# Stack fills moved off GpSimd, the order of SyncE's transfers changed, and the last group run in two halves

## The edit

GpSimd no longer fills `k_stack[2]`: ScalarE fills its first half in two pieces and VectorE its second, and ScalarE's fill of `k_stack[1]` is cut in two as well. GpSimd prepares the deviations of group 2 ahead of its loop. SyncE sends the first maximum rows ahead of the keys of group 1; in its loop the keys come first, then the store of an earlier group, and the loads of `x` and the context stand ahead of the maximum rows and the first regrouping. TensorE's filler matmuls become 18 and 12 in place of 8 and 8. After the last chunk each engine has straight code: group 6's hidden products alternate between two banks, all but the first behind the last weighted values, and group 7 runs in two halves of 256 tokens that write to banks of their own, with `x` stored by halves; ScalarE issues two of the last four regrouping transfers. The diff leaves out constants, unchanged context and small renamings.

```diff
...
-            return (ps_a[:], ps_s1[:, 0], ps_s1[:, 1], ps_c[:])[c] if g == NG - 1 else ps_c[:]
-
-        LAST = NC + 2 * CH
+            return ps_a[:] if g == NG - 2 and c % 2 == 1 else ps_c[:]
+        def last_up_bank(half, c):
+            return ((ps_s1[:, 1], ps_a, ps_s2[:, 0], ps_s1[:, 0]),
+                    (ps_a, ps_s2[:, 0], ps_s1[:, 0], ps_c))[half][c][:, 0:HT]
+        def last_down_bank(half):
+            return (ps_s1[:, 1], ps_a)[half][:, 0:HT]
+        def last_transposed_bank(half):
+            return (ps_s1[:, 0], ps_c)[half][:, 0:HT]
...
                 load(out[:, g * PAIRS:(g + 1) * PAIRS], x_all[:, g * PAIRS:(g + 1) * PAIRS], y_out)
+            def store_last(half):
+                sp.wait_ge(y_done, NG + half)
+                tiles = slice(LG * PAIRS + 2 * half, LG * PAIRS + 2 * half + 2)
+                load(out[:, tiles], x_all[:, tiles], y_out)
...
             load_ctx(2)
-            load_keys(1)
             load_x(3)
...
             load_max_rows(0)
+            load_keys(1)
             load_queries(1)
...
-            for i in range(NG + 2):
+            for i in range(NG):
                 if group(i + 2):
                     load_keys(i + 2)
+                if group(i - 3):
+                    store_y(i - 3)
                 if group(i - 1):
...
                     load_queries(i + 2)
-                if group(i + 1):
-                    load_max_rows(i + 1)
-                if group(i):
-                    regroup(i, 0)
-                if group(i - 2):
-                    store_y(i - 2)
                 if group(i + 5):
...
                     load_ctx(i + 5)
-            sp.wait_ge(y_out, 16 * NG)
+                if group(i + 1):
+                    load_max_rows(i + 1)
+                regroup(i, 0)
+            store_y(LG - 2)
+            regroup(LG, 1, range(1))
+            store_y(LG - 1)
+            store_last(0)
+            store_last(1)
+            sp.wait_ge(y_out, 16 * (NG + 1))
...
             inverse_deviation(1, 0)
-            pool.wait_ge(halves_in, 16)
-            for half in range(2):
-                nc.gpsimd.tensor_copy(k_stack[2][:, half * HP:(half + 1) * HP].rearrange("p h (b s) -> p (h b) s", s=S),
-                                      halves_sb[:, 128 + S:128 + 2 * S].unsqueeze(1)
-                                      .broadcast_to([128, HP * 2 * PAIRS, S])).then_inc(k_set[2], 1)
+            inverse_deviation(2, 0)
...
-            for t in range(LAST):
+            for t in range(NC):
                 i, n = t // CH, t % CH
-                if t < NC:
-                    low_probs(t)
-                if t == 0:
-                    inverse_deviation(2, 0)
+                low_probs(t)
                 if group(i + 3) and n == 3:
...
                     inverse_deviation(i - 1, 1)
+            for half in range(2):
+                pool.wait_ge(mv_done[1], PAIRS * LG + 2 * (half + 1))
+                if half == 0:
+                    pool.wait_ge(normed_done[1], LG)
+                nc.gpsimd.tensor_scalar(var_eps[1][:, 2 * half:2 * half + 2], mean_var[1][:, 2 * half:2 * half + 2, 1], EPS,
+                                        None, ALU.add).then_inc(var_done[1], 1)
+                pool.wait_ge(var_done[1], NG + half)
+                nc.gpsimd.tensor_tensor(rstd[1][:, 2 * half:2 * half + 2], var_eps[1][:, 2 * half:2 * half + 2],
+                                        minus_half[:, 0:2], ALU.pow).then_inc(rstd_done[1], 1)
         @block.scalar
...
                 nc.scalar.copy(ffn16[:].rearrange("p j d -> p (j d)"), ps_c[:]).then_inc(ffn16_done, 1)
+            def last_normed_out(half):
+                act.wait_ge(normed_t_ps[1], NG + half)
+                nc.scalar.copy(normed_t[1][:, half * HT:half * HT + HT], last_transposed_bank(half)).then_inc(normed_t_ready[1], 1)
+            def last_hidden(half, c):
+                act.wait_ge(f1_ps, 4 * (LG + half) + c + 1)
+                act.wait_ge(f2_ps, LG)
+                nc.scalar.activation(h_q[:, c, half * HT:half * HT + HT], last_up_bank(half, c), ACT.Relu,
+                                     bias=b1_sb[:, c:c + 1], saturate=False).then_inc(h_done, 1)
+            def last_ffn_out(half):
+                act.wait_ge(f2_ps, NG + half)
+                nc.scalar.copy(ffn_last[:, 2 * half:2 * half + 2].rearrange("p j d -> p (j d)"),
+                               last_down_bank(half)).then_inc(ffn16_done, 1)
...
             keys_high(1)
+            fill_keys(1, HP, HP + 4)
             normed_out(1, 0, ps_a)
+            values_high(0)
             queries_high(1)
-            values_high(0)
-            fill_keys(1, HP, H)
+            fill_keys(1, HP + 4, H)
+            fill_keys(2, 0, 4)
             max_rows_out(0)
             values_high(1)
-            for t in range(LAST):
+            fill_keys(2, 4, HP)
+            for t in range(NC):
                 i, n = t // CH, t % CH
-                if t < NC:
-                    exponentials(t)
+                exponentials(t)
                 if t == 0:
...
+            hidden(LG - 1, 0, up_bank(LG - 1, 0))
+            act.wait_ge(attn_q_done, PAIRS * NG)
+            act.wait_ge(x1_done, 2 * LG)
+            for half in range(2):
+                act.dma_start(part(attn, half)[:, 1, :, S:2 * S],
+                              part(attn_q, 1)[:, 1, :, 2 * half + 1]).then_inc(attn_in, 16)
+            for c in range(1, 4):
+                hidden(LG - 1, c, up_bank(LG - 1, c))
+            ffn_out(LG - 1)
+            for half in range(2):
+                last_normed_out(half)
+                for c in range(4):
+                    last_hidden(half, c)
+                last_ffn_out(half)
         @block.vector
...
+            def last_stats(half):
+                dve.wait_ge(x1_done, 2 * LG + half + 1)
+                if half == 0:
+                    dve.wait_ge(mv_done[1], PAIRS * LG)
+                for j in (2 * half, 2 * half + 1):
+                    nc.vector.bn_stats(stats[1][:, j], x_tile(LG, j)).then_inc(bn_done[1], 1)
+            def last_variance(half):
+                dve.wait_ge(bn_done[1], PAIRS * LG + 2 * (half + 1))
+                dve.wait_ge(normed_done[1], LG)
+                for j in (2 * half, 2 * half + 1):
+                    nc.vector.bn_aggr(mean_var[1][:, j], stats[1][:, j]).then_inc(mv_done[1], 1)
+            def last_apply(half):
+                dve.wait_ge(normed_t_ps[1], LG)
+                dve.wait_ge(rstd_done[1], NG + half)
+                for j in (2 * half, 2 * half + 1):
+                    last = nc.vector.tensor_scalar(normed[1][:, j], x_tile(LG, j), mean_var[1][:, j, 0:1],
+                                                   rstd[1][:, j:j + 1], ALU.subtract, ALU.mult)
+                last.then_inc(normed_done[1], 1)
+            def add_last_ffn(half):
+                dve.wait_ge(ffn16_done, NG + half)
+                xs = x_all[:, LG * PAIRS + 2 * half:LG * PAIRS + 2 * half + 2]
+                nc.vector.tensor_tensor(xs, xs, ffn_last[:, 2 * half:2 * half + 2], ALU.add).then_inc(y_done, 1)
             def set_key_mask():
...
             fill_queries(1)
-            fill_values(1)
             values_low(0)
...
             norm_variance(2, 0)
+            fill_values(1)
+            norm_apply(2, 0)
             values_low(1)
-            norm_apply(2, 0)
-            for t in range(LAST):
+            fill_half_keys(2, HP)
+            for t in range(NC):
                 i, n = t // CH, t % CH
...
                     add_ffn(i - 3)
-                if t == CH * (NG + 1) + 5:
-                    add_ffn(NG - 1)
                 if t == 0:
...
                     quantize_weights()
+            attention_out(LG, 2)
+            add_attention(LG, 0)
+            last_stats(0)
+            last_variance(0)
+            add_ffn(LG - 2)
+            attention_out(LG, 3)
+            last_apply(0)
+            add_attention(LG, 1)
+            last_stats(1)
+            last_variance(1)
+            add_ffn(LG - 1)
+            last_apply(1)
+            add_last_ffn(0)
+            add_last_ffn(1)
...
                     pe.wait_ge(normed_t_ready[1], g + 1)
-                elif g < NG - 1:
+                elif g < LG - 1:
                     pe.wait_ge(h_done, 4 * g + c)
+                elif c >= 2:
+                    pe.wait_ge(h_done, 4 * g + c - 1)
                 nc.tensor.matmul(ps, w1_sb[:, c * 128:(c + 1) * 128], normed_t[1][:], start=True,
...
+            def last_transposes(half):
+                pe.wait_ge(normed_done[1], NG + half)
+                if half == 1:
+                    pe.wait_ge(ffn16_done, LG)
+                bank = last_transposed_bank(half)
+                for j in range(2):
+                    last = nc.tensor.transpose(bank[:, j * 128:(j + 1) * 128], normed[1][:, 2 * half + j], id_sb)
+                last.then_inc(normed_t_ps[1], 1)
+            def last_up(half, c):
```

(59 more changed lines are left out.)

## The program it belongs to

```python
# 64 sequences, 64 queries and 64 keys each, D = 128, 16 heads of 8, hidden width 512
Q, K, V = proj(layernorm(x), Wq, bq), proj(ctx, Wk, bk), proj(ctx, Wv, bv)
attn = einsum('bhqd,bhkd->bhqk', Q, K) * 8 ** -0.5
attn = softmax(where(mask | key_mask, -inf, attn))          # masked entries become 0
x = x + einsum('bhqk,bhkd->bhqd', attn, V)                   # heads side by side again
h = float_quantize(relu(layernorm(x) @ w1.T + b1), 4, 3)     # 8-bit float
x = x + float_quantize(h @ float_quantize(w2, 4, 3).T + float_quantize(b2, 5, 10), 5, 10)
```

## The kernel as it stood

| | |
|---|---|
| time, median of 3 runs (lowest to highest) | 261.24 us (257.49 to 262.52) |
| profiled execution: its own time / its span | 263.03 us / 261.1 us |
| TensorE matmuls busy | 189.7 us, 73% |
| VectorE busy | 173.7 us, 67% |
| ScalarE busy | 141.3 us, 54% |
| GpSimd busy | 108.0 us, 41% |
| granted TensorE clock, mean | 0.791 |
| chain that ended last, by engine | DVE 29%, PE 22%, issue 18%, SPq 10%, POOL 9%, DMA 8% |

### Profiler output for the unedited kernel

The page is one execution under the profiler, slowest core; times in us unless marked ns, Lnnn a source line. Parts: engine busy times, 40 slices in busy tenths (PEclk is TensorE's granted clock), DMA queues, the critical chain, the costliest instruction groups (busy, mean ns, idle before and its releaser), DMA issues.

```text
span 261.1 us, 7898 instructions
## 1 busy us (share of the span) xinstructions
PE 189.7 (73%) x3255; PEld 126.4 (48%) x3255; DVE 173.7 (67%) x447; ACT 141.3 (54%) x229; POOL 108.0 (41%) x108
## 2 busy tenths in 40 slices
PE   7732976369398489949957996699489759657392
PEld 2311552248367357735655675368366535532231
DVE  4879396597967967896758777795576773571401
ACT  4650172327468438745963786397458648803231
POOL 1796000516438514752545365254435535730100
PEclk9995577559869659977996899599759858958959
DMA  6440006302042131200430042113111011001011
GB/s 228 134 142 0 3 7 204 124 23 63 10 137 68 48 109 62 84 21 7 151 111 24 15 120 68 25 43 102 46 28 52 14 25 54 23 10 50 10 43 40
DMA packets 20683, 16.50 MB, mean 63 GB/s; under 512 B 10652, under 2 KB 17448, under 8 KB 20648
## 3 DMA queue, kind: packets, MB, share of 16 engines
q1 hardware_dynamic: 20264, 15.79, 19.9%
q10 hardware_dynamic: 384, 0.21, 0.3%
HBM read 5.11 MB, written 2.10 MB: 28 GB/s over the span
## 4 chain that ended last, share of the span: by engine, by line
DVE 29%; PE 22%; issue 18%; SPq 10%; POOL 9%; DMA 8%; ACT 2%; POOLq 1%; DVEq 0%
SPq L195 10%; DVE normed L468 7%; DVE row_max L482 6%; PE ps_c L760 5%; POOL p_lo L325 4%; PE ps_a L661 4%; DMA attn<-attn_q 4%; DMA q_stack<-q_lo 3%; PE ps_c L673 3%; DVE stats L454 3%; POOL k_stack L317 3%; DVE p_inv L519 2%; DVE x_all L530 2%; PE ps_s L704 2%; PE ps_s L731 2%
## 5 line engine op out<-in xcount | busy, mean ns | idle before, releaser
L325 POOL TENSOR_TENSOR p_lo<-probs,p_hi 128x512 f16<-128x512 f32 x64 | 74.4, 1165 | 104.4 <-ACT p_hi L396 104.4
L482 DVE TENSOR_REDUCE row_max<-ps_s 128x8 f32<-128x512 f32 x64 | 43.3, 683 | 15.1 <-PE ps_s L704 14.5
L393 ACT ACTIVATE probs<-ps_s 128x512 f32<-128x512 f32 x64 | 38.2, 596 | 10.5 <-PE ps_s L731 9.2
L704 PE MATMUL ps_s<-k_stack,q_stack 96*64 96x64 f16 x1024 | 30.6, 211 | 16.3 <-DMA q_stack<-q_lo 15.9
L468 DVE TENSOR_SCALAR normed<-x_all,mean_var,rstd 128x128 f32<-128x128 f32 x64 | 31.8, 558 | 12.5 <-POOL rstd L300 12.5
L760 PE MATMUL ps_c<-normed_t,weights_sb 128*128 128x512 f32 x58 | 37.6, 734 | 2.2 <-ACT h_q L381 1.7
L396 ACT ACTIVATE p_hi<-ps_s 128x512 f16<-128x512 f32 x64 | 37.9, 592 | 0.0
L704 PEld LDWEIGHTS ps_s<-k_stack,q_stack 96*64 96x64 f16 x1024 | 25.1, 126 | 20.7 <-DMA q_stack<-q_lo 17.2
L731 PE MATMUL ps_s<-q_stack,k_stack 98*64 98x64 f16 x1024 | 31.5, 210 | 2.1 <-DMA q_stack<-max_rows 2.1
L731 PEld LDWEIGHTS ps_s<-q_stack,k_stack 98*64 98x64 f16 x1024 | 24.0, 122 | 13.7 <-issue 8.6
L381 ACT ACTIVATE h_q<-ps_c,weights_sb 128x512 fp8e4<-128x512 f32 x29 | 19.9, 687 | 15.4 <-PE ps_c L760 15.0
(11 more groups left out here) (77 smaller groups left out, 287.0 us busy)
## 6 DMA issues: line engine op xcount, KB each, us to landing
x_all<-in_x SPq DMA_DIRECT2D x8, 256.0 KB, 3.7
ctx_all<-in_ctx_t SPq DMA_DIRECT2D x8, 256.0 KB, 3.9
k_stack<-k_hi SPq DMA_DIRECT2D x16, 128.0 KB
q_stack<-q_hi SPq DMA_DIRECT2D x16, 128.0 KB
attn<-attn_q SPq DMA_DIRECT2D x64, 32.0 KB, 1.9
out<-x_all SPq DMA_DIRECT2D x8, 256.0 KB, 2.1
k_stack<-k_lo SPq DMA_DIRECT2D x8, 128.0 KB
q_stack<-q_lo SPq DMA_DIRECT2D x8, 128.0 KB
```

Of the source, the lines that this page charges most:

```text
L325: nc.gpsimd.tensor_tensor(p_lo[:, c % 4], probs[:, c % 2], p_hi[:, c % 4], ALU.subtract).then_inc(p_lo_done, 1)
L393: nc.scalar.activation(probs[:, c % 2], ps_s2[:, c % 2], ACT.Exp, scale=HD ** -0.5).then_inc(p_done, 1)
L482: nc.vector.tensor_reduce(row_max[:, n // 2, 8 * (n % 2):8 * (n % 2) + 8], ps_s1[:, n % 2].rearrange("p (h k) -> p h k", h=8), AX_X, ALU.m ...
L704: last = nc.tensor.matmul(part(ps_s1, half)[:, n % 2, h * S:(h + 1) * S], q_stack[g % STACKS][0:S1_ROWS, 8 * (n % 2) + h, tokens], k_stack ...
```

## Timing with the edit

Run time went down by 6.2%.

| | before | after |
|---|---|---|
| median | 261.88 us (4 runs, 257.49 to 262.68) | 243.61 us (4 runs, 242.17 to 244.31) |
| ratio, 95% interval | | 0.9385 (0.9248 to 0.9522) |
| span of the profiled execution | 261.1 us | 241.8 us |
| TensorE matmuls busy | 189.7 us, 73% | 188.9 us, 78% |
| VectorE / ScalarE busy | 173.7 / 141.3 us | 172.1 / 145.8 us |

The account below looks back on a forecast made before the run. The prediction took the kernel as bound by the way from one stage to the next, not by one engine. Its gains, 6 + 2 + 5 + 6 = 19 us, gave 242 us, with a range of 234 to 251 us.

Parts of the forecast that it names:

- the main mechanism: At the start: GpSimd's fill slows VectorE's normalization of group 1 (7.58 us against 1.87); moving it ends that 5.7 us earlier.
- the start: Up to the first scores and group 2's normalization: 6 us off the first scores and 2 us more for group 2.
- the order of the transfers: Steady part: maxima matmuls wait 12.7 us for last query rows, keys standing behind a store and two loads; 5 us back.
- 6 us for the first scores: At the start: fill moved to ScalarE and VectorE and first maximum rows sent sooner take 6 us off the first scores.
- 2 us for group 2: Group 2's normalization need not wait until 48.88 us; VectorE's later fills and group 2's keys move up: 2 us.
- The end: Last groups: fewer hidden products ahead, halved work about 3 us, normalization through regrouping 3 us, first half costs 2: 6 us net.
- The clock as the strongest way to a slower kernel: Whole kernel: mean clock falling from 0.791 to 0.70 stretches matmuls by 24.7 us, about 267 us; slower by over 2%: 0.02.

## Afterwards

### Why the prediction was right, and where its terms were off

The forecast was 242 us with 234 to 251 us as its range; measured were 243.6 and, again, 243.9 us. The total is right and so is the main mechanism. Of the terms the start was too small by 3.7 us and the order of the transfers too large by 2.3 to 2.7 us, and it is luck that these two errors go opposite ways and bring the sum as close as it is.

**The main cause, as forecast.** GpSimd's fill of a key stack held up VectorE's normalization of group 1, on the way to the first scores: 7.58 us with the fill beside it, 1.12 us without. With that fill given back to GpSimd in the kernel after, and taken from ScalarE and VectorE, the 7.58 us return and the kernel takes 249.3 us, 5.4 to 5.7 us more, a third of the 16 to 18 us gained. With the fill begun only behind the normalization in the kernel before, the normalization takes 1.12 us beside as much work on GpSimd, and the kernel 256.9 against 259.9 us: the overlap costs, not the fill.

**The start, 6 us for the first scores and 2 us for group 2 forecast, 11.7 us found.** The forecast counted the hold as 7.58 - 1.87 = 5.7 us. The 1.87 us were not the free duration: GpSimd's subtraction of a low part (1.15 us long, from 48.74 us) ran beside that normalization too, and one of its four instructions took 1.10 us. The free value is 1.12 us and the hold 6.5 us. It passed on to the first exponentials nearly one to one: 6.9 us later with the fill put back in the kernel after, 6.7 us earlier with the fill begun later in the kernel before.

What the forecast had no term for is the longer filler. With 8 and 8 filler matmuls instead of 18 and 12 the granted clock from 17 to 26 us was 0.81 instead of 1.00, the first exponentials came 1.8 us later and the kernel took 2.4 to 2.7 us more. The missing hold alone did not bring the clock back: with the fill begun later and the short filler it was 0.64, against 0.61 in the kernel before, and with the long filler and the hold 0.68. It took both.

By the start of group 1 the fill put back costs 68.19 - 62.12 = 6.1 us and the shorter filler 64.27 - 62.12 = 2.2 us, which leaves 3.4 us. Most of that lies between the first exponentials of group 0 and of group 1: 28.7 us in the kernel before and with its fill begun later, 25.6 to 26.7 us in the kernel after, with its fill put back and with its filler shortened. That is the forecast's 2 us for group 2. Its reading that group 2's normalization was late goes with the profile, and the cause in the kernel before is the place of its deviations behind GpSimd's first low part, for which GpSimd stood idle for 22.60 us. That moving them gave these 2 to 3 us is likely and not shown, since VectorE's and ScalarE's fills and copies were reordered in the same stretch. The order of the first transfers gave nothing: with the old one group 1 started at 61.72 us, against 62.12 us.

**The order of transfers, 5 us forecast, 2.3 to 2.7 us measured.** This is the mis-sized term in the other direction. TensorE's wait of 12.7 us for the last query rows was put down to the store and loads ahead of the keys, and 5 us of it were to come back. It fell by more, to 6.7 and 7.7 us in the two profiles of the kernel after, but with the loop's old order put back it rose only to 10.2 us, so 2.5 us of it are the order's, and the kernel took 246.2 us against 243.9 us. The queries also stand behind regrouping transfers that wait for the attention output, in the old order and in the new.

**The end, 6 us forecast, 5.4 to 6.4 us measured.** With the old end put back the kernel took 249.3 us against 243.9 us, and the stretch behind the last chunk's exponentials took 33.8 us against 27.9 us. The pieces named (one hidden product fewer ahead of the weighted values, halved products, two engines for the regrouping, with the filler between the halves at 1.30 us) are all in the chain; none was put back alone. Not named were group 6's turns through one bank: with the old end put back they took 2.85 us each at 0.50 of the clock, and their end came 0.3 us behind group 7's normalization. In the kernel before, where the clock had risen for the last two, group 7 did not wait for them.

**The clock as the strongest way to a slower kernel** went the other way: the profiled executions have a mean of 0.838, up from 0.791.

### What to carry to other kernels

Before moving work to GpSimd because it is idle, look at which VectorE instructions run beside it: a copy of 3.6 us there can stop an instruction of 0.34 us on VectorE for all its length, and a wait that keeps the two apart may be a gain in itself. When a duration is taken as the free one, look whether something ran beside it too. When a wait of TensorE is removed, read the granted clock again: here it came back to 0.64 or 0.81 only, until filler matmuls stood in the wait that was left, and these cost nothing. Look too for short work on an idle engine that stands in its program behind a wait it does not need. When transfers are reordered, list every wait that stands ahead of the one that matters: moving one away lets the queue stop at the next.

### What the runs showed of the hardware that was not expected

- The hold works in both directions: in the kernel after, VectorE's later fill of `q_stack` took 3.25 us beside GpSimd's low parts (2.28 us in the kernel before), the fill of `v_hi` 1.40 us instead of 0.45, and two of GpSimd's low parts, 1.15 us otherwise, took 1.55 and 2.47 us. The second began at 39.16 us, while VectorE's fill ran to 40.62 us. What was freed at 17 us is in a small part paid at 37 to 42 us:

```profile
36.92 1.55 POOL L345 TENSOR_TENSOR p_lo<-probs,p_hi 128x512 f16<-128x512 f32 x1 [3.37 <-ACT p_hi L439]
37.37 3.25 DVE L636 COPY q_stack<-halves_sb 128x8192 f16<-128x8192 f16 x1
39.16 2.47 POOL L345 TENSOR_TENSOR p_lo<-probs,p_hi 128x512 f16<-128x512 f32 x1 [0.69 <-ACT p_hi L439]
40.54 1.40 DVE L648 COPY v_hi<-halves_sb 128x1152 f16<-128x1152 f16 x1
```

- ScalarE's fill beside VectorE's normalization (1.89 us for 2,048 columns, at 16.47 us) held nothing: 1.12 us there, as with no fill on any engine beside it in the kernel before with the later fill.
- Ten filler matmuls, placed in a wait of 2.58 us, moved the mean clock of the following 9 us from 0.81 to 1.00; together with four more at a later place they were worth 2.4 to 2.7 us of a kernel of 244. With TensorE busy for 8.12 of the same 9 us but no such filler ahead of them, in the kernel before with the later fill, the mean clock was 0.64.
